# Routed experts in two passes of full and partial tiles, with paired input rows in the gate and up weights

**Profile.** How to read it: one execution, slowest core, us unless ns; L and a number is a source line. 1 busy time by engine, 2 the same in 40 slices (tenths; PEclk the granted TensorE clock), 3 DMA queues, 4 the chain that set the end, 5 groups by cost and what they waited for, 6 DMA issues and landing times.

```text
span 318.4 us, 6511 instructions
## 1 busy us (share of the span) xinstructions
PE 251.1 (79%) x1171; PEld 179.8 (56%) x1172; DVE 127.7 (40%) x627; ACT 99.2 (31%) x267; POOL 166.7 (52%) x145
## 2 busy tenths in 40 slices
PE   6957778999000598987899999999999999999600
PEld 6827346676000365654667777777777777767400
DVE  4578789544000032322333334333344333334215
ACT  3461401111000133332344444444444444444200
POOL 3244777777730014454555566656566655566620
PEclk9597999999755589999999999999999999999955
DMA  5899999999996439999856776767666777765578
GB/s 165 219 237 387 299 293 320 306 278 263 302 225 182 118 96 269 284 229 232 154 88 115 109 113 110 117 112 108 109 111 110 110 118 108 116 99 87 62 162 266
DMA packets 58558, 57.22 MB, mean 180 GB/s; under 512 B 6544, under 2 KB 56432, under 8 KB 58544
## 3 DMA queue, kind: packets, MB, share of 16 engines
q1 hardware_dynamic: 43520, 36.51, 43.8%
q0 software_dynamic: 13136, 18.78, 34.7%
q10 hardware_dynamic: 1888, 1.78, 2.3%
HBM read 32.35 MB, written 24.70 MB: 179 GB/s over the span
## 4 chain that ended last, share of the span: by engine, by line
PE 46%; SPq 31%; DMA 14%; issue 5%; DVE 1%; ACT 1%; POOLq 0%; DVEq 0%; ACTq 0%
PE pG L585 23%; DMA sum_dram<-xnT,idx 9%; SPq L226 9%; PE pY L601 8%; PE pY L600 8%; SPq L223 7%; PE pX L659 4%; SPq L228 4%; SPq L256 3%; SPq L257 3%; DMA rows<-rows_dram 3%; PE pH L591 2%; PE pH L592 2%; DMA xnT<-sum_dram 2%; DVE xs L982 1%
## 5 line engine op out<-in xcount | busy, mean ns | idle before, releaser
L385 POOL DMA_INDIRECT sum_dram<-xnT,idx x71 | 110.0, 1549 | 104.3 <-ACT xnT L487 76.8
L585 PE MATMUL pG<-wgu,rows 128*128 x284 | 99.8, 475 | 4.8 <-ACT rows L477 2.7
L585 PEld LDWEIGHTS pG<-wgu,rows 128*128 128x128 f32 x284 | 49.4, 194 | 23.8 <-issue 8.8
L865 DVE COPY hT<-pH 96x128 f32<-96x128 f32 x87 | 24.9, 286 | 90.6 <-PE pH L592 90.6
L366 POOL DMA_INDIRECT rows_dram<-rows,row_i x48 | 47.1, 981 | 20.1 <-issue 14.1
L463 ACT ACTIVATE sg<-pG 128x176 f32<-128x176 f32 x87 | 27.6, 318 | 82.7 <-PE pG L585 82.7
L487 ACT ACTIVATE xnT<-pY,wt 128x256 f32<-128x256 f32 x71 | 33.7, 474 | 60.1 <-PE pY L601 60.1
L659 PE MATMUL pX<-ident,rows 128*128 128x128 f32 x142 | 28.4, 282 | 30.0 <-DMA rows<-rows_dram 30.0
L600 PE MATMUL pY<-wd,hT 96*128 x142 | 42.5, 380 | 0.0
L601 PE MATMUL pY<-wd,hT 80*128 x142 | 42.4, 379 | 0.0
L659 PEld LDWEIGHTS pX<-ident,rows 128*128 128x128 f32 x142 | 19.6, 144 | 40.1 <-issue 28.4
(11 more groups left out here) (147 smaller groups left out, 183.2 us busy)
## 6 DMA issues: line engine op xcount, KB each, us to landing
rows<-rows_dram SPq DMA_DIRECT2D x71, 144.5 KB, 2.3
wgu<-in_L_ffn_gate_w_dram SPq DMA_DIRECT2D x8, 704.0 KB, 10.0
wgu<-in_L_ffn_up_w_dram SPq DMA_DIRECT2D x8, 704.0 KB, 12.0
wd<-in_L_ffn_down_w_dram SPq DMA_DIRECT2D x8, 384.0 KB, 10.2
rows_dram<-pad_rows SPq DMA_DIRECT2D x21, 144.5 KB
wd<-in_L_ffn_down_w_dram SPq DMA_DIRECT2D x8, 320.0 KB, 9.7
sum_dram<-pad_rows POOLq DMA_DIRECT2D x2, 1152.0 KB, 12.8
rows_dram<-pad_rows ACTq DMA_DIRECT2D x12, 144.5 KB
```

The costliest lines, as they stand in the source:

```text
L385: pool.indirect_dma_start(sums_dram[s % SUMS][:, :], bass.IndirectOffsetOnAxis(ap=idx[:, s:s + 1], axis=0), y[:, s, :], None, compute_op=A ...
L585: ins = nc.tensor.matmul(pG[par][:, 0:2 * M], left(k), w(k), start=(k == 0), stop=(k == K - 1))
```

**Timings so far.**

| what | value |
|---|---|
| time, median of 3 runs | 317.74 us (317.22 to 321.87) |
| the profiled execution: time, span | 320.26 us, 318.4 us |
| busy: TensorE, VectorE, ScalarE, GpSimd | 79%, 40%, 31%, 52% |
| DMA moved over the span | 57.22 MB in 58,558 packets, 180 GB/s |
| hardware queue of SyncE, software queue of GpSimd | 36.51 MB, 18.78 MB |
| expert weights, 8 transfers each: gate 704 KB, up 704 KB, down 384 and 320 KB | median 10.0, 12.0, 10.2 and 9.7 us to landing |
| pad blocks | 33 of 144.5 KB |

**Task.**

```python
x = x + tanh(g_xattn[0]) * (0.6 * sigmoid(si + sj + b) + 0.4 * layernorm(x))   # si, sj from ctx_512
xf = layernorm(x).reshape(1024, 256)
scores = sigmoid(xf @ w_router)
sfc = scores + corr_bias                       # 8 groups of 4 experts
# the 4 groups with the largest sum of their top two, then the top 6 experts in them
combine = scores at the 6 chosen experts, 0 elsewhere
g = einsum('th,ehm->etm', xf, gate_w)          # gate_w, up_w [32, 256, 176]
u = einsum('th,ehm->etm', xf, up_w)
eo = einsum('etm,emh->eth', silu(g) * u, down_w)
routed = einsum('te,eth->th', combine, eo)
shared = silu(xf @ sh_gate_w) * (xf @ sh_up_w) @ sh_down_w
out = x + tanh(g_ffn[0]) * (routed + shared)
```

**Patch.**

- Tiles are numbered in two passes: first each expert's full tiles of the first 512 tokens, then its remaining tiles. A tile of the first pass may be loaded once the first half is scattered, one of the second once all is. Experts without tokens get no tile. Rounds are of 16 tiles, and whole rounds run; the loop has 64 tiles.
- There are no pad blocks. An expert's last tile starts earlier, so that it ends with the expert's last row; rows in front of its own go to dump rows of the sum by limits on their index. One transfer zeroes 128 rows ahead of each region, behind the weights in the queue.
- Gate and up weights lie with input rows 2p and 2p+1 on partition p, 1,408 contiguous bytes instead of 704; the transposes of rows take every second column.
- All expert weights are loaded ahead of the loop; the last batch's gate and up follow the shared experts' output, whose buffers lie there.
- The shared experts run with the weights stationary, three chunks of 128 columns for 256 tokens at a time, without transposes; their output is stored as the start of the first sum. Sigmoids become tanh of half the argument.

```diff
-RING = 4
+ROUND = 16
+XRING = 4
+YRING = ROUND
...
-        wgu = sb("wgu", [P, E, K, 2 * M])
+        wgu = sb("wgu", [P, E, 2, K, M])
...
+        def load(eng, t, s, free=True, all_placed=False):
+
+            at = eng.value_load(tiles[1:2, bass.ds(t, 1)], min_val=0, max_val=E * REGION - P)
+            if not all_placed:
+                need = eng.value_load(tiles[2:3, bass.ds(t, 1)], min_val=0, max_val=1) + 1
+                eng.wait_ge(s_phase, need)
...
+            eng.dma_start(xg[:, s % XRING, :], rows_dram[bass.ds(at, P), :]).then_inc(s_load[s % XRING], 16)
...
-            for n in range(FIRST):
-                load_expert_weights(sp, n)
...
-                    at = sp.value_load(pad_at[0:1, bass.ds(q * 4 + i, 1)], min_val=0, max_val=IDLE - P)
-                    sp.dma_start(rows_dram[bass.ds(at, P), :], pad_rows[:, :]).then_inc(s_pads, 16)
...
+            for i in range(8):
+                es = slice(i * BATCH, (i + 1) * BATCH)
+                sp.dma_start(wd0[:, es, :], down_w[es, 0:M1, :].rearrange("e p c -> p e c")).then_inc(s_expw[i], 16)
+                sp.dma_start(wd1[:, es, :], down_w[es, M1:M, :].rearrange("e p c -> p e c")).then_inc(s_expw[i], 16)
+                if i == 7:
+                    for b in range(B):
+                        sp.wait_ge(s_init[b], 16)
+                for g, w in enumerate((gate_w, up_w)):
+                    sp.dma_start(wgu[:, es, g, :, :].rearrange("p e k m -> p e (k m)"),
+                                 w[es].rearrange("e (p k) m -> p e (k m)", k=K)).then_inc(s_expw[i], 16)
+            sp.wait_ge(s_const, 3)
+            sp.dma_start(rows_dram.rearrange("(e q) c -> q e c", q=REGION)[0:P, :, :],
+                         zeros[:, :].unsqueeze(1).to_broadcast([P, E, ROW])).then_inc(s_guard, 16)
+            for i in range(8):
+                sp.wait_ge(s_expw[i], 64)
+                sp.sem_inc(s_ready, BATCH)
+
+            sp.wait_ge(s_scat, 16 * JH * TOPK)
+            sp.sem_inc(s_phase, 1)
+            sp.wait_ge(s_rest, 16 * (J - JH) * TOPK)
+            sp.wait_ge(s_guard, 16)
+            sp.sem_inc(s_phase, 1)
...
+            def shared_gate_up(u):
+                b, c = u // C, CHUNKS[u % C]
...
+                for i, w in enumerate((sgate, sup)):
+                    for k in range(K):
+                        ins = nc.tensor.matmul(pG[u % 2][0:m, i * GROUP * P:(i + 1) * GROUP * P], w[:, k, c],
+                                               xnT[:, k, b * GROUP * P:(b + 1) * GROUP * P], start=(k == 0), stop=(k == K - 1))
...
+                    ins = nc.tensor.transpose(pX[par][:, k * P:(k + 1) * P], xg[:, s, 0:H].rearrange("t (p k) -> t k p", k=K)[:, k, :], ident[:, :])
...
+                    ins = nc.tensor.matmul(pG[par][:, 0:2 * M].rearrange("t (g m) -> t g m", g=2), xT[:, par, k, :],
+                                           wgu[:, bass.ds(e, 1), :, k, :].rearrange("p e g m -> p (e g) m"),
+                                           start=(k == 0), stop=(k == K - 1))
...
+            link(V.tensor_scalar(full_i[:, :, :], cnt_i[:, :, :], P.bit_length() - 1, None, ALU.logical_shift_right))
+            V.tensor_copy(seg[:, 0, :], full_i[:, 0, :])
+            link(V.tensor_tensor(seg[:, 1, :], full_i[:, 1, :], full_i[:, 0, :], ALU.subtract))
...
+                V.tensor_scalar(idx[:, s:s + 1], xg[:, s % XRING, H + E:ROW].bitcast(I32), high[:, bass.ds(t, 1)],
+                                low[:, bass.ds(t, 1)], ALU.min, ALU.max).then_inc(s_taken, 1)
```

More of the change, by code:

```diff
@@ L44, in gated_xattn_moe @@
     M2 = M - M1
-    SH = sh_gate_w.shape[1] // M
+    MS = sh_gate_w.shape[1]
+    CHUNKS = [slice(c, min(c + P, MS)) for c in range(0, MS, P)]
+    C = len(CHUNKS)
     PER = E // GROUPS
@@ L136, in gated_xattn_moe @@
[L136 to L140, removed]
+        full_i = sb("full_i", [P, 2, E], I32)
+        seg = sb("seg", [P, 2, E])
+        tend = sb("tend", [P, 2, E])
+        tbase = sb("tbase", [P, 2, E])
+        zero = sb("zero", [P, 1])
+        past = sb("past", [P, 2, E])
+        cur = sb("cur", [P, 2, E])
@@ L141, in gated_xattn_moe @@
+        picked = sb("picked", [P, 3, 2 * E])
+        found = sb("found", [P, 3])
+        limit = sb("limit", [P, 1])
+        begin = sb("begin", [P, 1])
+        tile_of = sb("tile_of", [P, 3])
+        tiles = sb("tiles", [3, P], I32)
+        low = sb("low", [P, P])
+        high = sb("high", [P, P])
+        round_at = sb("round_at", [1, ROUNDS - 2])
+        round_is = sb("round_is", [1, ROUNDS - 2])
         last_f = sb("last_f", [1, 1])
         last_i = sb("last_i", [1, 1], I32)
-        pad_at = sb("pad_at", [1, E], I32)
@@ new lines, in gated_xattn_moe @@
+        xT = sdown[:, :, :].rearrange("p i c -> p (i c)")[:, 0:4 * P].rearrange("p (s k t) -> p s k t", s=2, k=K)
+        y = ([xnT[:, k, s * H:(s + 1) * H] for k in range(K) for s in range(T // H)]
+             + [w[:, :, :].rearrange("p j e -> p (j e)")[:, 0:H] for w in (scores, chosen, key, mark)]
+             + [rows[:, j, 0:H] for j in range(4)])
+        ON_ROWS = YRING - 4
+        late = wgu[:, E - BATCH:E, :, :, :].rearrange("p e g k m -> p (e g k m)")
+        sh = late[:, 0:2 * C * GROUP * P].rearrange("p (a c t) -> p a c t", a=2, c=C)
@@ L248, in _ @@
-            for n in range(FIRST):
-                load_expert_weights(sp, n)
[L251 to L255, removed]
-                    at = sp.value_load(pad_at[0:1, bass.ds(q * 4 + i, 1)], min_val=0, max_val=IDLE - P)
-                    sp.dma_start(rows_dram[bass.ds(at, P), :], pad_rows[:, :]).then_inc(s_pads, 16)
+            sp.dma_start(wr[:, :, :], w_router.rearrange("(p k) e -> p k e", k=K)).then_inc(s_wr, 16)
@@ L293, in _ @@
-            for s in range(REST):
-                reload(last + 1, s)
-            sp.wait_ge(s_taken, last * RING + (RING + REST))
-            sp.sem_inc(s_passed, 1)
-            sp.wait_ge(s_xTc, last * RING + (RING + REST))
-            sp.sem_inc(s_passed, 1)
-            for i, into in ends:
-                for s in range(i, RING, SUMS):
-                    sp.wait_ge(s_add[s], (last + (2 if s < REST else 1)) * 16)
+            with sp.Fori(1, ROUNDS) as i:
+                with sp.If(i < last + 1):
+                    for s in range(ROUND):
+                        load(sp, i * ROUND + s, s, all_placed=True)
@@ L304, in _ @@
+            sp.wait_ge(s_gu, last * ROUND + ROUND)
+            sp.sem_inc(s_passed, 1)
+            for i in range(SUMS):
+                for s in range(i, YRING, SUMS):
+                    sp.wait_ge(s_add[s], (last + 1) * 16)
                     sp.sem_inc(s_passed, 1)
@@ L324, in chain, with number @@
                 pool.wait_ge(s_pool, made[0])
+            def number(to, pattern, base, channel):
+                n = pattern[0][1]
+                chain(pool.iota(iota_i[0:to.shape[0], 0:n], pattern=pattern, base=base, channel_multiplier=channel))
+                chain(pool.tensor_copy(to, iota_i[0:to.shape[0], 0:n]))
             chain(pool.memset(ident[:, :], 0.0))
@@ new lines, in place, with add @@
+            def place(j, k):
+                done = s_scat if j < JH else s_rest
+                pool.indirect_dma_start(rows_dram[:, :], bass.IndirectOffsetOnAxis(ap=row_i[:, j, k:k + 1], axis=0),
+                                        rows[:, j, :], None).then_inc(done, 16)
+            def add(t, s, i):
+                if isinstance(t, int) and t < SUMS:
+                    pool.wait_ge(s_clear, 32)
+                    if t == 0:
+                        for b in range(B):
+                            pool.wait_ge(s_init[b], 16)
+                else:
+                    pool.wait_ge(s_add[(s - SUMS) % YRING], 16 * i + (16 if s >= SUMS else 0))
+                pool.wait_ge(s_yc, t + 1)
+                pool.sem_inc(s_go, 1)
+                pool.indirect_dma_start(sums_dram[s % SUMS][:, :], bass.IndirectOffsetOnAxis(ap=idx[:, s:s + 1], axis=0),
+                                        y[s], None, compute_op=ALU.add).then_inc(s_add[s], 16)
@@ L388, in _ @@
-            for s in range(RING):
-                turn(0, s, first=True)
+            pool.wait_ge(s_slot, 3)
+            for j in range(JH, J):
+                for k in range(TOPK):
+                    place(j, k)
+            for t in range(ROUND):
+                add(t, t, 0)
             last = load_last(pool)
-            with pool.Fori(1, FULL) as i:
+            with pool.Fori(1, ROUNDS) as i:
                 with pool.If(i < last + 1):
-                    for s in range(RING):
-                        turn(i, s)
@@ L395, in _ @@
-            for s in range(REST):
-                turn(last + 1, s)
+                    for s in range(ROUND):
+                        add(i * ROUND + s, s, i)
         @block.scalar
@@ L453, in _ @@
             sigmoid(7)
-            copy_score(1)
-            for b in range(2, B):
-                copy_xnT(b)
-                score(b)
-                copy_score(b)
```

(234 more changed lines are left out.)

471 lines of the change are left out of this document (196 added, 275 removed).

**Effect.** Change in run time: -2.9%.

| | median | ratio to the kernel before, 95% interval |
|---|---|---|
| before | 317.72 us (5 runs) | |
| the change | 309.79 us (307.07 to 312.73, 5 runs) | 0.971 (0.964 to 0.978) |
| before, in a later session | 314.04 us (7 runs) | |
| the change repeated, beside it | 308.25 us (307.09 to 313.48, 4 runs) | 0.979 (0.974 to 0.984) |

The medians are of all executions, the ratios of the fast ones alone, because some executions, two of the change's first five and one of the four later ones, were slow, over 1.5% above the fastest. The change makes the kernel 2 to 3% faster, 6 to 9 us, where 281 us were forecast; the second interval leaves open whether it is a full 2%.

A forecast was written before the change was run, and what follows sets the result against it. The prediction took the first possible row load of the routed loop and TensorE in the loop as bounds. First landing 93 + tiles 160 + loop excess 13 + end 13.4 = 279, plus 2 for overlooked waits: 281 us, range 268 to 299.

The forecast's parts named there:

- Seven tiles at 2.5 us: Routed loop: 64 tiles instead of 71, 2.5 us of TensorE each, 160 us in the sum, 17.5 us off the path.
- The case that the routing needs 65 tiles or more: Loop in rounds of 16: 80 tiles would run, 40 us more, about 321 us; slower overall was given 0.05.
- So of the 20 us I keep 13: Loop, first landing to last add: of 20 us beyond 71 x 2.5 before, 13 us stay, with zero-row collisions and low clock.
- late weights no longer disturb the loop: Loop: late expert weights, with which TensorE was busy only 8.23 of 10 us, now stand ahead of the loop.
- I put the first landing at 93 us: Start of the loop: first rows land at 93 us instead of 107.4, after all eight weight batches have landed.
- The stretch from 90 to 105 us: Ahead of the loop: the time in which pads trickle out while TensorE stands still goes away.
- The zero rows then collide with the first adds: Start of the loop: the zero-row transfer meets the first adds, one reason to keep 13 of the 20 us.
- The longer pieces of the gate and up weights should move faster: Weight loads ahead of the loop: longer pieces raise the transfer speed, helping the 93 us landing; no separate size given.
- The rate of 277 GB/s: DMA rate at 80 to 90 us before the change, used to price 1.7 MB more ahead of the loop at some 6 us.
- The end behind the last add, 13.4 us: End of the kernel: the time after the last add stays at 13.4 us.
- the shared layers and strided reads off the path: Wide shared layers and strided reads: taken as off the path or small, with no term in the sum.

**Why the forecast was too low.**

The time was forecast at 281 us, 268 to 299, and came out at 309.79. **The main cause of the measured outcome:** the loop runs 64 tiles instead of 71, and at 2.5 us of TensorE each this takes 17.5 us off; some 11 us of it are given back in the first 16 tiles, because the change issues their loads from ScalarE's queue, behind ScalarE's work on older tiles. With tiles 4 to 15 loaded by SyncE instead, and nothing else changed, the kernel took 296.9 us, 0.945 (0.937 to 0.952) of the kernel before, against 0.971 and 0.979 for the change. 5.5% of 314 us is 17.3 us: without that queue the gain is about that of the seven tiles. That nothing else of the change adds or costs a few microseconds is not shown.

Against the forecast, two terms of its sum missed by like amounts. The measured span of the change divides into 107.2 us to the first landing (93 were forecast), 160 for 64 tiles, 26.4 that the loop takes beyond that (13), and 13.0 of end (13.4); together 306.6.

**Seven tiles at 2.5 us: right.** Loads in the trace are 64, and TensorE is busy 30.00 of 30.00 us for 145 records in the undisturbed part, as before with 144. The case that the routing needs 65 tiles or more, and so 80 in whole rounds, named as the way to the other side, did not come.

**"So of the 20 us I keep 13": wrong, by 13.4 us.** This term stood for what the loop takes, from the first rows' landing to the last add's, beyond 2.5 us a tile. For the change it is 26.4 us: in its repeated profile the first rows land at 107.2, and the add for which the end waits starts at 289.79 and takes 3.79; 293.6 - 107.2 - 160 = 26.4. I had reasoned that late weights no longer disturb the loop and had not asked who issues the first 16 loads. ScalarE has work in the loop, and a load that it issues stands behind that work in its order. Here two tiles take 7.17 us: rows land, transposes, gate and up, a down projection, ScalarE's scaling, 1.2 us of look-ups and waits, the issue, 2.2 us of transfer. Tiles 4 to 15 are loaded in 40.2 us by ScalarE and in 28.0 by SyncE. In both profiles the zero rows have landed before the first of these loads, and with SyncE the granted clock is even lower (0.84 against 1.00 from 120 to 130 us), so neither is the cause. The excess of first to last transposes over 2.5 us a tile falls from 16.0 to 5.1 us by that edit alone, and the term itself from 26.4 to 16.1 (first landing 105.4, last add in the chain landed 281.5), near the forecast's 13. The Trainium skill says on the page "DMA: Bandwidth & Descriptors", in "Anatomy of one DMA — SWDGE (gpsimd) path", that any wait on a semaphore happens on the issuing sequencer before the transfer is dispatched. The trace agrees: the median load of these twelve lands 2.2 us after its issue by ScalarE and 2.5 after its issue by SyncE, so the transfer itself is no faster there and only the issue comes earlier.

**"I put the first landing at 93 us": wrong, by 14.2 us.** It came at 107 us, as late as before (107.4). The step of the sum that failed is the time of the release. The change frees the first tile only when all expert weights have landed, and in all six profiles that keep this order the first load is issued at 98.0 to 100.0 us; by the 2.14 us of a load before, 93 would have needed an issue at about 91. The rest of the miss is the load itself, which takes 7 to 9 us beside the zero rows in the five of these that have the zero rows ahead of the release, instead of 2.14. The stretch from 90 to 105 us, in which pads "trickle out", was counted as won, but the DMA engines of the kernel before were 0.97 busy from 90 to 100, at 224 GB/s. The last transfer ahead of the loop ended at 103.9 us before and at 99.2 with the change, 4.7 us earlier, and the slow first load took that back. With the first phase released as soon as the first half was scattered, and the weight batches announced between their issues, the first transposes came at 74.5 us and the kernel took 294.2 us, 0.936 (0.928 to 0.943). So that gate is a second, real cost, worth some 4 points on the repeated change's 0.979; yet less than half of the 33 us of earlier start arrived at the end, as single loads take 7 to 7.7 us while the DMA engines are full and ScalarE still issues them behind its work. How the two edits add up was not tried.

**"The zero rows then collide with the first adds": they do not, and moving them saves nothing.** In the change repeated they have landed at 116.4, and the first add starts at 119.4; what they meet is the first loads. With the zero rows behind the release the kernel took 311.6 us, 0.988 (0.979 to 0.997). The first tile came earlier (103.0 us) and the following ones at 109.0.

**"The longer pieces of the gate and up weights should move faster": by too little to see.** With the old layout, 704 bytes instead of 1,408, the weights landed at 98.4 us against 99.2, and the kernel took 309.0 us; with the loads on SyncE as well, 296.5 us against 296.9 with the new layout. From 80 to 90 us the old layout moved 325 and 316 GB/s in two profiles, the new one 343, 343 and 347 in three with the zero rows in the same place: a small difference that does not reach the landing. The Trainium skill, on the page "DMA: Bandwidth & Descriptors", in "Specifications", puts the least transfer for line rate at 512 bytes; both pieces are above it, and the measurement agrees. The rate of 277 GB/s that the forecast took from the profile before was no measure of short pieces; what held it down there was not tried.

**The end behind the last add, 13.4 us, and the shared layers and strided reads off the path: right.** The end is 13.0 us (306.6 - 293.6). The wider shared layers leave TensorE idle from about 65 us in the change, while it waits for rows until 107; before, it was idle from 80.

What stays open: the profile of before lies above its median, so its own excess in the first tiles (11.1 us there) and with it the net loss of 4.9 us between the two profiles are uncertain by some microseconds. The comparison that carries the verdict, loads on one queue or the other, does not rest on it.

**What to carry to other kernels.**

A shorter loop is worth its tiles only if the loop is fed as before: look up, for every load on the path, which engine issues it and what stands ahead of it in that engine's order, above all when a change moves loads from an idle queue to one with work. Of a start, ask what releases it and when that ends; bytes taken from the front are no gain when others take their place. Weights in pieces of 1,408 bytes instead of 704, and a transfer that only changed places, moved nothing here.

**What was unexpected of the hardware.**

A load of 144.5 KB of rows that takes 2.1 to 2.2 us on half-empty DMA engines (busy share 0.39 to 0.52) takes 7 to 9 us while weights, scatters or zero rows fill them (8.78, 7.70, 7.31 us, at a share of 1.07 to 1.11). Weight loads of the transposes that read every second column take 195 ns instead of 140, and a tile's 2.5 us do not show it: 30 us of a busy TensorE hold 145 or 146 matmul records with them and 144 to 147 without.
